# Cell scan: on the vector engine, the masked retrieval of one half goes in front of the other half's weighing

## What was changed

In each step, `take_read(t, 0)` is issued before `weigh(t - 1, 1)` instead of behind it, and the same in the tail behind the loop. The operations of the second half of the step keep their order (weigh 0, take_read 1, update 0), and no other engine's list is touched.

```diff
                 for t in range(T):
                     decay_state(t, 0)
+                    take_read(t, 0)
                     if t:
                         weigh(t - 1, 1)
-                    take_read(t, 0)
-                    if t:
                         update(t - 1, 1)
                     decay_state(t, 1)
                     weigh(t, 0)
                     take_read(t, 1)
                     update(t, 0)
+                take_read(T, 0)
                 weigh(T - 1, 1)
-                take_read(T, 0)
                 update(T - 1, 1)
                 take_read(T, 1)
```

## The program it belongs to

```python
def step(S, inp):
    logits_t, k_t, v_t, beta_t, q_t = inp
    ...                                       # uw: softmax weights of the top 2 of 4 blocks
    kn = k_t / (jnp.linalg.norm(k_t, axis=-1, keepdims=True) + 1e-06)
    retrieved = jnp.einsum('bnij,bnj->bni', S, kn)
    delta = v_t - retrieved
    outer = delta[..., :, None] * kn[..., None, :]
    S_upd = jnp.tanh(beta_t[..., None] * S + outer)
    w = uw[..., None, None]
    S_new = (1.0 - w) * S + w * S_upd
    Sq = jnp.einsum('bnij,bj->bni', S_new, q_t)
    block_out = Sq * (Sq * jax.nn.sigmoid(Sq))
    out_t = jnp.einsum('bn,bnd->bd', sm, block_out)
    return (S_new, out_t)
S_final, outs = jax.lax.scan(step, S0, (logits, kv[..., 0, :], kv[..., 1, :], beta, q))
```

## Where the time went without the edit

| what | before |
| --- | --- |
| time, median of 3 runs | 3378.11 us (3372.27 to 3386.69) |
| the profiled execution, its own time | 3373.57 us |
| its span in the profile | 3371.3 us |
| busy over the span: PE, DVE, ACT, POOL | 69%, 60%, 32%, 30% |
| 200 to 600 us (in the scan), 400 us: PE, DVE, ACT, POOL busy | 321.82, 309.68, 75.81, 159.25 us |
| granted TensorE clock in that stretch | 1.00 |
| 200 to 1100 us: DVE waits for the tanh before `weigh` (L2321) | 184.9 us, 463 times, longest 0.5 us |

### One profiled run, no edit

The page is one execution under the profiler, slowest core; times in us unless marked ns, Lnnn a source line. Parts: engine busy times, 40 slices in busy tenths (PEclk is TensorE's granted clock), DMA queues, the critical chain, the costliest instruction groups (busy, mean ns, idle before and its releaser), DMA issues. The chain is left out here.

```text
span 3371.3 us, 50722 instructions
## 1 busy us (share of the span) xinstructions
PE 2332.2 (69%) x18150; PEld 1534.0 (46%) x18150; DVE 2016.3 (60%) x4546; ACT 1062.9 (32%) x1939; POOL 995.1 (30%) x1651
## 2 busy tenths in 40 slices
PE   4588888888888577999996768992065278740364
PEld 2344444444444354666663555771044145520243
DVE  4477777777777645666663454648822267649321
ACT  3111111111111233555553233751022146620222
POOL 1233334343343211111110021000066465400465
PEclk9799999999999687999997886986567579965666
DMA  2533433443443100000000000001055200010453
GB/s 65 127 72 79 89 81 69 89 87 69 82 88 62 40 10 1 2 2 2 2 2 8 14 7 2 4 4 50 20 113 108 63 3 4 4 51 0 94 103 68
DMA packets 229153, 155.03 MB, mean 46 GB/s; under 512 B 119450, under 2 KB 219058, under 8 KB 224818
## 3 DMA queue, kind: packets, MB, share of 16 engines
q1 hardware_dynamic: 203570, 135.06, 17.9%
q0 software_dynamic: 16896, 12.60, 2.8%
q10 hardware_dynamic: 8448, 4.20, 0.4%
HBM read 127.57 MB, written 23.21 MB: 45 GB/s over the span
## 5 line engine op out<-in xcount | busy, mean ns | idle before, releaser
L2282 POOL TENSOR_TENSOR cell1s_keep<-cell1s_S,cell1s_gate 128x256 f32<-128x256 f32 x512 | 315.3, 616 | 617.1 <-DVE cell1s_decay L2307 617.1
L2375 PE MATMUL cell1s_psP<-cell_dm,cell_lhs 104*128 104x256 f32 x1024 | 358.1, 431 | 200.1 <-DVE cell_dm L2315 193.2
L2354 ACT ACTIVATE cell1s_psU<-cell1s_psP 128x256 f32<-128x256 f32 x512 | 188.4, 368 | 836.6 <-PE cell1s_psP L2375 836.6
L2321 DVE TENSOR_TENSOR cell1s_wt<-cell1s_psU,cell1s_gate 128x256 f32<-128x256 f32 x512 | 217.6, 425 | 214.4 <-ACT cell1s_psU L2354 214.4
L2375 PEld LDWEIGHTS cell1s_psP<-cell_dm,cell_lhs 104*128 104x128 f32 x1024 | 152.9, 188 | 405.1 <-DVE cell_dm L2315 371.3
L2363 PE MATMUL cell1s_psR<-cell1s_S,cell1s_lhs 128*72 128x256 f32 x1028 | 308.5, 381 | 14.5 <-POOL cell1s_lhs L2275 13.2
L2370 PE MATMUL cell1s_psP<-cell1s_decay,ident 128*128 128x256 f32 x1024 | 305.5, 380 | 8.4 <-DVE cell1s_decay L2307 8.4
L798 DVE TENSOR_REDUCE cluster_nmax<-cluster_psQ 128x2 f32<-128x512 f32 x256 | 165.1, 687 | 160.2 <-PE cluster_psQ L989 159.3
L2307 DVE TENSOR_TENSOR cell1s_decay<-cell1s_S,cell1s_gate 128x256 f32<-128x256 f32 x512 | 217.7, 425 | 33.0 <-DMA cell1s_gate<-cell_gate 13.2
L2370 PEld LDWEIGHTS cell1s_psP<-cell1s_decay,ident 128*128 128x128 f32 x1024 | 188.9, 188 | 66.1 <-DVE cell1s_decay L2307 14.7
L2315 DVE TENSOR_TENSOR cell_dm<-cell1s_psR,cell1s_mask 40x256 f32<-40x256 f32 x514 | 208.3, 405 | 1.0 <-PE cell1s_psR L2363 0.9
(11 more groups left out here) (469 smaller groups left out, 4954.7 us busy)
## 6 DMA issues: line engine op xcount, KB each, us to landing
cell1s_gate<-cell_gate SPq DMA_DIRECT2D x128, 544.0 KB, 8.5
moe6e_w<-in_m_w SPq DMA_DIRECT2D x48, 256.0 KB, 2.7
moe8e_w<-in_m_w SPq DMA_DIRECT2D x48, 256.0 KB, 2.8
cell_lhs<-cell_kn SPq DMA_DIRECT2D x512, 8.0 KB
cell_dm<-cell_v SPq DMA_DIRECT2D x256, 8.0 KB
moe6e_w<-in_m_w SPq DMA_DIRECT2D x48, 64.0 KB, 2.8
moe8e_w<-in_m_w SPq DMA_DIRECT2D x48, 64.0 KB, 3.0
cell_v<-cell1p_raw SPq DMA_DIRECT2D x8, 256.0 KB, 2.5
```

The lines of the kernel that those rows point to most:

```text
L2282: g.tensor_tensor(half(keep, h).rearrange("p q (n i) -> p q n i", n=BL), half(S, h).rearrange("p q (n i) -> p q n i", n=BL), om.unsqueeze( ...
L2321: v.tensor_tensor(half(wt, h).rearrange("p q (n i) -> p q n i", n=BL), psU[h][:, 0:256].rearrange("p (q n i) -> p q n i", q=2, n=BL), w.un ...
L2354: nc.scalar.activation(psU[h][:, 0:256], psP[h][:, 0:256], ACT.Tanh).then_inc(u_ready[h], 1)
L2375: nc.tensor.matmul(psP[h][:, 0:256], lhs2[0:DEEP, k % 2, s, h], dm[0:DEEP, k % 2, s, h], start=False, stop=True).then_inc(pre_ready[h], 1)
```

## Forecast, written ahead of the run

The prediction took a 256-step recurrence over two halves, coupled by the vector engine's fixed order, as the bound. A step falls from 3.88 to 3.68 us, 51 us over 256, less 5 us given back: 3332 us, range 3318 to 3374.

## On the chip

New time over old: 0.9852, so faster.

| what | before | after |
| --- | --- | --- |
| time, median | 3377.64 us (4 runs, 3372.27 to 3386.69) | 3328.82 us (4 runs, 3322.64 to 3331.13) |
| ratio of after to before | | 0.9852, 95% interval 0.9835 to 0.9869 |
| the profiled execution, its own time / span | 3373.57 / 3371.3 us | 3326.85 / 3324.6 us |

The account below looks back on a forecast made before the run.

Parts of the forecast that it names:

- the new ring: Chain of waits through both halves in the 256-step recurrence, update 0 back to update 0: 3.68 us a step, before 3.88.
- The 1.28 us: Time from a half's update to its retrieval with no weighing in front, read in the last step; 1.60 in steady state.
- The 5 us taken off: Part of the 51 us gain given back, because in steady state the read product queues behind the other half's last product.
- The price: Weighing of half 1 waits for retrieval 0, and its update follows as a dependent operation: 0.44 us, not 0.34 + 0.34.
- Weighing 0 off the ring: Half 0's weighing can start about 1.60 us after retrieval 0, ahead of retrieval 1 at 2.06 us.
- The way to slower: Retrieval ready 1.42 us after its update when TensorE is busy, both halves: 3.96 us, about 3398 us; slower by over 0.5%: 0.08.

## Afterwards

### Why the prediction was right

**The main cause.** The retrieval is `take_read`, which masks the read product; the weighing is `weigh`, which needs the tanh of its half. Before, the vector engine took the retrieval of half 0 behind the weighing of half 1, and that weighing waited 0.40 us for its tanh. So the next product of half 0 could not start before the tanh of half 1 was done, and the other way round. The pace was a ring, a closed chain of waits through both halves: product, tanh, weighing, retrieval of the other half, 3.88 us a step. Two more rows of the kernel before, a tanh and the next half's product:

```profile
800.67 0.37 ACT L2354 ACTIVATE cell1s_psU<-cell1s_psP 128x256 f32<-128x256 f32 x1 [1.57 <-PE cell1s_psP L2375]
...
801.87 0.70 PE L2375 MATMUL cell1s_psP<-cell_dm,cell_lhs 104*128 104x256 f32 x2 [0.37 <-DVE cell_dm L2315]
```

From the product at 799.94 it is 0.73 us to its tanh (800.67), 0.40 to the weighing (801.07), 0.34 to the other half's retrieval (801.41) and 0.46 to that half's product (801.87): 1.93 us, half a step. With the retrieval of half 0 in front, the tanh of half 1 is off the ring, and the step takes 3.66 us. The test that shows it is one insertion in two orders: a second ACTIVATE ahead of the tanh of half 1, 0.28 us a step, cost the kernel before 73.5 us (3378.3 to 3451.78, one run; its step grew from 3.88 to 4.17 us), and the changed kernel nothing (ratio to the kernel before 0.9849, against 0.9852 without it).

**The terms of the sum.** The prediction gave the new ring as update 0, 1.28 us to retrieval 0, 0.34 to weighing 1, 0.44 to update 1, 1.28 to retrieval 1, 0.34 to update 0: 3.68 us, a gain of 0.20 us a step and 51 us in all. The trace of the changed kernel has 1.30, 0.34, 0.45, 1.23 and 0.34: 3.66 us, and the scan became 54.2 us shorter. The 1.28 us, which set the sum, came from the last read of the scan in the kernel before, which had no weighing in front of its retrieval. It held in the middle of the scan within 0.05 us, partly by luck, as the next paragraph shows.

**The 5 us taken off.** The prediction took 5 us off its gain for the read product queueing behind the other half's last product. That queueing is there, in half 0 only, and larger: the read's matmul starts 0.67 us after the update in half 0 (802.04 to 802.71), behind the last product of half 1, and 0.57 us after it in half 1 (804.13 to 804.70), with no product in front. The retrieval comes 0.07 us later for it (1.30 against 1.23), which over 256 steps is some 18 us, not 5. It did not show in the sum because the 1.28 us were too long for a read that does not queue: such a read takes 1.23 us in the middle of the scan, in half 1 here and in both halves of the kernel with both retrievals moved ahead.

The 1.28 us were read in an unusual step. In every eighth step, the first of a chunk, both retrievals of the changed kernel come about 0.07 us later (1.37 us at 798.25 to 799.62, 1.30 at 800.40 to 801.70), and the last read of the scan is that of such a step. In the kernel's text `take_read` waits there for one semaphore more; that this is the reason was not tested. The ring has two reads, so twice 0.05 us a step more than cancel the 0.07.

What kept the time at 48.8 us less, rather than 54.2, lies outside the scan: in the profiled pair the unchanged part behind it took 6.7 us longer, which is within the spread of runs. So the mechanism was right, but that the predicted 3332 us (range 3318 to 3374) met the measured 3328.82 so closely is partly luck.

**The price.** The prediction said that weighing 1 would wait for the retrieval and that update 1 would follow it at once as a dependent operation. It does: 0.45 us from weighing 1 to update 1, where an operation that does not need the result of the one ahead follows after 0.34. The Trainium skill, "VectorE: DVE Perf Modes", section "The DRAIN you can't avoid", says that the next operation does not start until the pipe of the one ahead is empty, and that one that is not held starts earlier. The trace agrees with the second part: the weighing starts 0.34 us after a retrieval of 0.42 us, so before that has ended. The update, which waits for the weighing's result by a semaphore, starts 0.45 us after a weighing of 0.41 us.

**Weighing 0 off the ring.** The prediction had the weighing of half 0 ready 1.60 us after retrieval 0, ahead of retrieval 1 at 2.06, which leaves 0.12 us after its own 0.34. The trace leaves 0.07 (0.41 us from weighing 0 to retrieval 1). A second ACTIVATE ahead of the tanh of half 0 showed that this slack is all there is: of its 0.28 us a step 0.21 came onto the step, and the kernel took 3386.10 us in one run.

**The way to slower.** The prediction's strongest case against itself was that both retrievals are ready 1.42 us after their updates and not 1.28, about 3398 us in all. That did not happen (1.30 and 1.23). The same move does turn into a loss when it is made for both halves: with the retrieval of half 1 put in front of the weighing of half 0 too, the kernel took 3418.42 us, 1.2% more than before. Then weighing 0, like weighing 1, stands between a retrieval and the update that depends on it, and its 0.34 + 0.44 us come onto the ring in place of the 0.34 from retrieval 1 to update 0. Both reads take 1.23 us there, so the step is 2 x (1.23 + 0.34 + 0.44) = 4.02 us, and 4.04 on average, as both reads take 1.30 us in every eighth step.

**What was mis-sized in the experiments.** The three expectations for an added ACTIVATE counted it at its duration, 0.37 us. Two in a row start 0.28 us apart and last 0.38 us. The Trainium skill, "ScalarE: Activation LUTs", section "What ACT_TABLE_LOAD costs", states that ACTIVATEs back to back overlap by about 93 ns; the trace agrees, with 0.10 us.

**Left open.** The mirror of the change, only half 1's retrieval in front, was not tried. By the ring it should give about the same time, but no run shows it. The two insertions that cost time were each run once; their steps in the trace (3.88 and 4.17 us) carry the reading.

### What to carry to other kernels

Where two halves of a recurrence share an engine that works in a fixed order, write down the ring: from the start of one operation to the start of the next one that needs it, through both halves and back. An operation that waits for a slow partner holds everything listed behind it; put ahead of it what is ready sooner, but only as far as nothing that the next update needs is pushed into the ring. The same move made for one half saved 48.8 us here and for both halves lost 40.

### What the runs showed of the hardware that was not expected

Between 200 and 600 us, with the granted TensorE clock at 1.00 in every kernel, TensorE was busy 321.82 us in the kernel before (3.88 us a step) and 349.79 us with both retrievals moved ahead (4.04 us a step): the slower kernel did fewer matmuls (1189 against 1237) and shows the busier TensorE. The fastest, the changed kernel, shows the busiest, 362.37 us. The busy time counts overlapping matmuls once, and the profile models where a matmul ends. In the kernel before, the read's matmul (800.47) starts while the product ahead of it (799.94, 0.70 us) is still running; with both retrievals moved ahead, it (800.15) starts after that product (799.27, 0.70 us) has ended. In a chain like this the busy time of TensorE did not tell which order is faster; the length of a step did.
